# r mixed on the tokens, new products first, and new load and engine orders in a one-layer vision tower

### What is the reference?

```python
h = concat([cls_token, patchify(x) @ W.T + b]) + pos_enc          # 37 tokens an image, C = 256

# mixing, on a = layernorm(h); y = layernorm(a) * ln_w + ln_b
x_prev = pad(y[:, :-1])                                           # the token before, zero for the first
K = (y * mk + x_prev * (1 - mk)) @ Wk.T
V = (y * mv + x_prev * (1 - mv)) @ Wv.T
R = sigmoid((y * mr + x_prev * (1 - mr)) @ Wr.T)
S[t] = S[t - 1] * sigmoid(time_decay) + K[t]
h = h + a + (R * (S * exp(time_first) + K) * V) @ Wo.T

# feed forward; fp4(.) rounds blocks of 16 values to the FP4 grid times max|block| / 6
u = fp4(layernorm(h))
hid = silu(u @ fp4(w_gate).T) * (u @ fp4(w_up).T)                 # 704 wide
out = h + fp4(hid) @ fp4(w_down).T
```

### What was edited?

r is mixed on the tokens like k and v, so its scaled weights, the passes that made them and half of its products go, and one own part and one mixing pass for each group are added. In `embed` the product with the positions goes first, in `mix_out` the product with the residual. `gate_up` does the products with the high parts first and waits for the rests only before the products that read them. Part one of the gate and up weights and the positions are loaded ahead of the embedding's first weights, part two ahead of the second patches, the down weights ahead of the third patches. More units round in fused form, and all engines' lists and the banks' jobs have a new order. GpSimd and VectorE exchange some passes. The lists of VectorE and ScalarE are cut here.

```diff
@@ -82,10 +82,9 @@
 
 
 
-WEIGHT_MIXED = "r"
-TOKEN_MIXED = [kind for kind in "rkv" if kind not in WEIGHT_MIXED]
-
-FUSED = (6, 7, 16)
+TOKEN_MIXED = "rkv"
+
+FUSED = (6, 7, 8, 11, 13, 14, 15, 16)
 
 EPS = 1e-5
 
@@ -100,13 +99,13 @@
 STAT_BANK = 4
 
 BANK_JOBS = {
-    0: [("em", 0), ("wt", 1, 1), ("wt", 3, 1), ("gu", 0, 2), ("gu", 1, 1), ("ht", 0, 1), ("ht", 2, 0)],
-    1: [("wt", 0, 0), ("v", 1), ("wo", 2), ("dn", 0)],
-    2: [("wt", 0, 1), ("wt", 2, 0), ("xt", 0), ("gu", 0, 1), ("gu", 1, 0), ("gu", 2, 0), ("dn", 1)],
-    3: [("em", 1), ("zt", 1), ("v", 0), ("k", 1), ("wo", 1), ("xt", 2), ("ht", 0, 2), ("ht", 2, 1)],
-    5: [("zt", 0), ("wt", 1, 0), ("wt", 3, 0), ("dt", 2), ("gu", 2, 1), ("ht", 1, 2)],
-    6: [("em", 2), ("k", 0), ("wo", 0), ("xt", 1), ("dt", 0), ("ht", 0, 0), ("ht", 1, 1)],
-    7: [("r", 0), ("zt", 2), ("r", 1), ("wt", 2, 1), ("gu", 0, 0), ("dt", 1), ("gu", 1, 2), ("ht", 1, 0), ("dn", 2)],
+    0: [("em", 0), ("r", 0), ("wo", 0), ("gu", 0, 1), ("gu", 1, 2), ("ht", 0, 1), ("ht", 1, 1)],
+    1: [("wt", 0, 0), ("wt", 2, 0), ("wt", 3, 0), ("xt", 1), ("dt", 1), ("gu", 2, 1), ("ht", 2, 0)],
+    2: [("wt", 0, 1), ("k", 1), ("wo", 2), ("xt", 2), ("dn", 0)],
+    3: [("em", 1), ("zt", 2), ("wt", 2, 1), ("xt", 0), ("gu", 0, 2), ("dt", 0), ("ht", 1, 0), ("dn", 2)],
+    5: [("zt", 0), ("zt", 1), ("v", 0), ("wt", 1, 1), ("gu", 0, 0), ("dt", 2), ("ht", 0, 2), ("ht", 2, 1)],
+    6: [("em", 2), ("r", 1), ("v", 1), ("wt", 3, 1), ("gu", 1, 1), ("ht", 0, 0), ("dn", 1)],
+    7: [("k", 0), ("wt", 1, 0), ("wo", 1), ("gu", 1, 0), ("gu", 2, 0), ("ht", 1, 2)],
 }
 
 
@@ -167,8 +166,6 @@
         dn_nat = sb("dn_nat", [P, KC, INNER])
         w_t = sb("w_t", [P, FC, C])
         att_t = sb("att_t", [P, 4, KC, C])
-        own_w = sb("own_w", [P, 3, KC, C])
-        prev_w = sb("prev_w", [P, 3, KC, C])
         gu_t = [sb(f"gu_t{part}", [P, KC, 2 * INNER], F32R) for part in range(2)]
         dn_t = sb("dn_t", [P, IC, C])
 
@@ -241,7 +238,6 @@
         s_ln1 = [sem(f"ln1_step{j}") for j in range(TILES)]
         s_z = sem("normed_ready")
         s_mix = sem("mix_own_part_ready")
-        s_mixw = [sem(f"mixing_weights_{kind}_scaled") for kind in "kvr"]
         s_mixed = sem("mixed_ready")
         s_kv = [sem(f"kv_step{g}") for g in range(len(GROUPS))]
         s_bn3 = [sem(f"ln3_stats_step{j}") for j in range(TILES)]
@@ -288,17 +284,17 @@
                 sp.dma_start(dn_nat[:, :, :], w_down).then_inc(s_dn, 16)
 
             load_part(0)
+            load_part(1)
+            load_positions()
             load_embed(0)
             load_patches(0)
             load_embed(1)
-            load_positions()
-            load_part(1)
+            load_part(2)
             load_patches(1)
+            load_down()
             load_patches(2)
-            load_part(2)
             load_part(3)
             load_mixing()
-            load_down()
             for j in range(TILES):
                 bank, used = bank_of("dn", j)
                 sp.wait_ge(free[bank], used + 1)
@@ -390,35 +386,37 @@
                 scale_unit(nc.gpsimd, pool, u)
 
             constants()
-            back_by_m(0)
             selection()
+            round_by_m(0)
+            dequant(1)
             ln1_small(0)
-            back_by_m(1)
+            dequant(0)
             ln1_small(1)
-            dequant(1)
+            round_by_m(2)
             ln1_small(2)
-            round_by_m(2)
+            back_by_m(2)
+            dequant(2)
             round_by_m(3)
+            ln3_small(0)
             back_by_m(3)
             round_by_m(4)
-            ln3_small(0)
-            back_by_m(4)
             dequant(3)
             ln3_small(1)
+            back_by_m(5)
             ln3_small(2)
-            back_by_m(5)
+            dequant(7)
+            back_by_m(4)
             dequant(5)
-            back_by_m(8)
+            dequant(4)
+            dequant(8)
+            round_by_m(10)
+            round_by_m(9)
             back_by_m(9)
             dequant(9)
-            back_by_m(10)
-            dequant(10)
-            round_by_m(11)
-            round_by_m(13)
+            dequant(11)
+            dequant(13)
             dequant(12)
-            back_by_m(13)
-            round_by_m(14)
-            dequant(16)
+            dequant(14)
 
@@ -467,15 +465,6 @@
                                                scale=vec[:, 3, k:k + 1], bias=vec[:, 4, k:k + 1])
                 ins.then_inc(free[bank], 1)
 
-            def scale_weights(m):
-
-                act.wait_ge(s_att, 16)
-                act.wait_ge(s_prep, 1)
-                for k in range(KC):
-                    for w, share in ((own_w, vec), (prev_w, one_minus)):
-                        nc.scalar.activation(w[:, m, k, :], att_t[:, m, k, :], ACT.Copy,
-                                             scale=share[:, m, k:k + 1]).then_inc(s_mixw[m], 1)
-
             def own_part(g, m):
 
                 lo, hi = SPAN[g]
@@ -585,86 +574,87 @@
                                      banks[bank][0:rows, 0:(c1 - c0) * C], ACT.Copy).then_inc(free[bank], 1)
 
             load_vectors()
+            decay_tables()
+            magnitude(0)
             negative_identity()
-            magnitude(0)
-            decay_tables()
+            magnitude(1)
             first_factors()
-            weights_out(0, 0)
-            weights_out(0, 1)
-            magnitude(1)
             norm(0)
+            magnitude(2)
+            affine(0)
+            own_part(0, 2)
+            own_part(0, 0)
             residual(0)
-            affine(0)
-            own_part(0, 0)
-            own_part(0, 1)
-            scale_weights(2)
-            magnitude(2)
             norm(1)
             residual(1)
+            own_part(0, 1)
+            weights_out(0, 0)
+            affine(1)
+            weights_out(0, 1)
             receptance(0)
-            affine(1)
             magnitude(3)
             norm(2)
+            weights_rest(0, 0)
             residual(2)
             affine(2)
+            own_part(1, 2)
+            weights_rest(0, 1)
             own_part(1, 0)
+            magnitude(4)
             own_part(1, 1)
+            receptance(1)
             weights_out(1, 0)
             weights_out(1, 1)
-            magnitude(4)
-            receptance(1)
+            weights_out(2, 0)
+            weights_rest(1, 0)
+            x_norm(0)
+            weights_out(2, 1)
             silu_table()
-            weights_rest(0, 0)
-            weights_rest(0, 1)
-            weights_out(2, 0)
-            weights_out(2, 1)
-            x_norm(0)
             weights_rest(1, 1)
             magnitude(5)
             magnitude(6)
-            weights_rest(1, 0)
...
@@ -850,153 +840,148 @@
             block_scale(0)
             block_inverse(0)
             scaled(0)
-            magic(0)
-            round_by_m(0)
-            dequant(0)
             block_max(1)
             block_scale(1)
+            magic(0)
             others()
+            block_inverse(1)
+            scaled(1)
+            back_by_m(0)
+            magic(1)
+            round_by_m(1)
+            back_by_m(1)
+            block_max(2)
             embed_stats(0)
             embed_mean(0)
-            block_inverse(1)
+            block_scale(2)
             embed_variances(0)
-            scaled(1)
-            block_max(2)
-            magic(1)
-            block_scale(2)
-            round_by_m(1)
-            block_max(3)
+            block_inverse(2)
+            scaled(2)
+            block_max(5)
             embed_stats(1)
             embed_mean(1)
-            block_inverse(2)
+            magic(2)
+            embed_variances(1)
+            block_max(3)
+            mix(0, 2)
+            block_scale(5)
+            mix(0, 0)
             block_scale(3)
-            embed_variances(1)
-            scaled(2)
-            mix(0, 0)
+            block_inverse(3)
             embed_stats(2)
-            block_inverse(3)
+            scaled(3)
             embed_mean(2)
-            block_max(4)
             mix(0, 1)
             embed_variances(2)
-            magic(2)
-            block_scale(4)
-            scaled(3)
-            block_inverse(4)
-            block_max(5)
-            scaled(4)
-            magic(3)
-            back_by_m(2)
             scan(0)
             sum_and_key(0)
-            block_scale(5)
+            block_max(4)
             times_value(0)
+            block_scale(4)
             times_receptance(0)
+            block_inverse(4)
             block_inverse(5)
+            scaled(4)
+            mix(1, 2)
+            mixing_stats(0)
+            magic(3)
             mix(1, 0)
-            dequant(2)
+            mixing_mean(0)
+            scaled(5)
...
@@ -1024,18 +1009,20 @@
             def embed(j):
 
                 n = COUNT[j]
+                ps, done = take("em", j)
+                if j == 0:
+                    pe.wait_ge(s_select, 1)
```

(246 more changed lines are left out.)

5 lines of the change are left out of this document (1 added, 4 removed).

### What does the profiler show before the change?

The page is one execution under the profiler, slowest core; times in us unless marked ns, Lnnn a source line. Parts: engine busy times, 40 slices in busy tenths (PEclk is TensorE's granted clock), DMA queues, the critical chain, the costliest instruction groups (busy, mean ns, idle before and its releaser), DMA issues.

```text
span 71.1 us, 1189 instructions; the slowest of 8 cores (70.1 to 71.1 us)
## 1 busy us (share of the span) xinstructions
PE 62.0 (87%) x359; PEld 50.7 (71%) x359; DVE 54.1 (76%) x165; ACT 42.3 (60%) x101; POOL 33.2 (47%) x67
## 2 busy tenths in 40 slices
PE   0899599589997999999989949999999999999910
PEld 0899465377656979989865738798799798886500
DVE  0049435898999997999999957999989999993020
ACT  3500899409879797998197669464669365543000
POOL 5400056060599798704797925087337629201000
PEclk9999999999999999999999999999999999999996
DMA  0799999999600000000000000000000000002201
GB/s 0 198 185 257 276 273 323 321 346 338 259 36 6 0 5 0 9 0 0 0 0 0 9 0 0 0 0 0 0 0 0 0 0 0 0 9 63 70 5 37
DMA packets 2179, 5.38 MB, mean 76 GB/s; under 512 B 394, under 2 KB 892, under 8 KB 2044
## 3 DMA queue, kind: packets, MB, share of 16 engines
q1 hardware_dynamic: 2028, 5.29, 25.2%
q10 hardware_dynamic: 144, 0.01, 0.1%
HBM read 4.99 MB, written 0.30 MB: 74 GB/s over the span
## 4 chain that ended last, share of the span: by engine, by line
PE 42%; DMA 20%; DVE 15%; SPq 7%; ACT 5%; issue 4%; POOL 3%; DVEq 0%
DMA att_t<-in_w_mix 20%; PE bank L1131 17%; PE bank L1167 11%; SPq L271 3%; PE bank L1073 3%; POOL ln L331 3%; PE bank L1018 2%; DVE s_sb L784 2%; PE bank L1144 2%; SPq L275 2%; PE bank L1200 2%; DVE sk_sb L794 2%; DVE bank L805 1%; DVE mixed L774 1%; ACT own_w L476 1%
## 5 line engine op out<-in xcount | busy, mean ns | idle before, releaser
L1131 PE MATMUL bank<-gu_t,x_dqt 128*111 128x512 f32 (+5 forms) x60 | 12.9, 364 | 0.0
L1018 PE MATMUL bank<-ident 128*128 128x128 f32 x64 | 10.0, 311 | 2.1 <-POOL cst L340 2.0
L1018 PEld LDWEIGHTS bank<-ident 128*128 128x128 f32 x64 | 9.2, 222 | 2.8 <-POOL cst L340 2.0
L1131 PEld LDWEIGHTS bank<-gu_t,x_dqt 128*128 128x128 f32 (+2 forms) x60 | 9.7, 183 | 1.5
L1033 PE MATMUL bank<-w_t,patch_t 128*111 128x256 f32 (+2 forms) x36 | 8.7, 388 | 1.8 <-DMA patch_t<-in_patches 1.8
L319 POOL TENSOR_TENSOR gu_nat<-q_abs,gu_nat 128x768 f32<-128x768 bf16 (+1 forms) x3 | 4.5, 1487 | 9.6 <-DVE gu_nat L313 9.5
L1167 PE MATMUL bank<-dn_t,h_dqt 128*111 128x256 f32 (+5 forms) x36 | 8.8, 380 | 0.0
L1033 PEld LDWEIGHTS bank<-w_t,patch_t 128*111 128x111 f32 (+2 forms) x36 | 5.6, 165 | 4.2 <-DMA patch_t<-in_patches 2.2
L688 DVE TENSOR_REDUCE bank<-gu_nat 128x48 f32<-128x768 f32 (+1 forms) x4 | 3.6, 892 | 5.2 <-DMA gu_nat<-in_w_gate_up 5.2
L516 ACT ACTIVATE q_abs<-gu_nat 128x768 bf16<-128x768 f32 (+1 forms) x4 | 3.1, 787 | 6.4 <-DVE gu_nat L707 6.4
L1167 PEld LDWEIGHTS bank<-dn_t,h_dqt 128*111 128x111 f32 (+5 forms) x36 | 5.5, 165 | 1.6 <-issue 0.3
(11 more groups left out here) (109 smaller groups left out, 149.5 us busy)
## 6 DMA issues: line engine op xcount, KB each, us to landing
gu_nat<-in_w_gate_up SPq DMA_DIRECT2D x3, 384.0 KB, 9.6
att_t<-in_w_mix SPq DMA_DIRECT2D x1, 1024.0 KB, 14.2
w_t<-in_w_embed SPq DMA_DIRECT2D x2, 384.0 KB, 6.7
dn_nat<-in_w_down SPq DMA_DIRECT2D x1, 704.0 KB, 15.4
patch_t<-in_patches SPq DMA_DIRECT2D x1, 363.0 KB, 10.9
patch_t<-in_patches SPq DMA_DIRECT2D x1, 333.0 KB, 7.1
gu_nat<-in_w_gate_up SPq DMA_DIRECT2D x1, 256.0 KB, 11.4
patch_t<-in_patches SPq DMA_DIRECT2D x1, 192.0 KB, 11.1
```

Source lines behind the costliest of these rows:

```text
L1018: nc.tensor.matmul(banks[bank][:, 0:P], ident[:, :], ident[:, :], start=True, stop=True)
L1131: last = nc.tensor.matmul(both(ps[0:n, 0:2 * cn]), x_dqt[a][:, j, k, t0:t0 + n], both(gu_t[w][:, k, :])[:, :, c0:c0 + cn], start=(i == 0), ...
```

### What were the times without the change?

| | |
|---|---|
| median of 3 runs | 73.17 us (72.76 to 74.83) |
| profiled execution | 72.85 us, span 71.1 us |
| busy share of the span | PE 87%, DVE 76%, ACT 60%, POOL 47% |
| chain that ended last | PE 42%, DMA 20%, DVE 15%, SPq 7%, ACT 5%, issue 4%, POOL 3% |
| busy in 20 to 25 us, of 5.00 | PE 4.56, DVE 5.00, ACT 4.13, POOL 4.44 |
| busy in 42.5 to 50 us, of 7.50 | PE 7.50, DVE 6.96, ACT 4.56, POOL 3.92 |
| busy in 50 to 60 us, of 10.00 | PE 10.00, DVE 9.69, ACT 6.60, POOL 5.67 |
| busy in 60 to 67.8 us, of 7.80 | PE 7.74, DVE 4.29, ACT 2.37, POOL 0.99 |
| granted TensorE clock | 1.00 up to 67.8 us |

### What did the forecast say?

Bound by a chain across engines, not one engine, where the change acts; TensorE full from gate/up to 67.8 us. 73.2 - 2.3 (earlier norm) - 0.9 (filler and late passes) = 70.0 us, range 68.2 to 72.6.

### Did it help?

New time over old: 0.9728, so faster.

The changed kernel took 70.88 us (median of 4, 70.44 to 72.04), the kernel before 72.97 us beside it (72.51 to 74.83): a ratio of 0.9728, 95% interval 0.9677 to 0.978, so 2.0 us less (1.6 to 2.4). A ratio compares only executions in which no group of cores ran at a lower granted clock than the rest. The profiled execution has a span of 68.6 us.

The account below looks back on a forecast made before the run.

Parts of the forecast that it names:

- Mixing weights land 2.2 us later, k still starts at 22.6 and its scan at 24: First token group: down weights (704 KB) loaded ahead delay the mixing weights 2.2 us; scan still 4 us earlier.
- Of the 4 us gained at the first scan, 2.3 us remain at the second tile's norm: From first scan to second tile's norm (41.41 us): late patch loads and queued TensorE work leave 2.3 us of 4.
- VectorE mixes r for 0.76 and 0.63 us more, and gains over 1 us on balance: VectorE before gate/up: r's mixing adds 0.76 and 0.63 us; weight passes moved to GpSimd leave over 1 us net gain.
- r's new form takes 1.7 us of scalings and 2.2 us of products away: Ahead of the scans: four ScalarE scalings (1.7 us) and half of r's matrix products (about 1.0 and 1.2 us) go.
- Fillers and late passes give 0.9 us: Before and within gate/up: filler calls fall from nine to three; with late passes this saves 0.9 us.
- The rival, weights too late for gate/up: GpSimd's three more weight passes (1.66 us each) delay weights two and three: 75.0 us; slower by over 2% had 0.08.

### Why the time was right and half of the reasons were not

The forecast was 70.0 us and a gain of 3.2 us; measured were 70.88 us, 2.0 us less than before (1.6 to 2.4). Direction and range held. The sum had two terms, 2.3 us at the second tile's norm and 0.9 us behind it; in the profiled executions, which lie 2.48 us apart at the last sum, they measured 2.08 and 0.40 us.

**The main cause.** In the profiled executions the last sum starts 2.48 us earlier (65.74 against 68.22 us), and 2.27 us of that lies behind the scan of the second token group: from it to the last sum the kernel took 34.95 us before and 32.68 us after. It takes the new lists of the engines and the new order of TensorE's products together. Old lists and old products: 34.95 us. Old lists, new products: 34.93 us. New lists, old products: 36.04 us. Both new: 32.68 us. With the new lists, the form of r and the loads make no difference to this stretch: with r on weights again it stayed at 32.68 us, with the old loads at 32.69 us.

The first gate/up product starts 8.39 us behind the second scan instead of 10.00 us, which is 1.61 of the 2.27 us. By the traces this adds up from three steps. The turn of the first normed tile starts 0.75 us sooner (7.03 us behind the scan instead of 7.78). Its evacuation gains another 0.38 us (7.47 instead of 8.60): in the kernel before, ScalarE's norm of the second tile stood in the way; in the changed kernel that norm is over by then, and ScalarE waits for the turn. And gate/up follows 0.92 us behind the evacuation instead of 1.40 us, since it starts with the high parts and no longer waits for the tile's rest (the write of that rest now starts at 41.47 us, the products at 41.45 us). "Lists" stands here for the lists, the banks' jobs, the fused units and the passes exchanged between engines; which of these, or which single move, matters most was not tried. Moving only the first tile's evacuation ahead in the old kernel, without its late fillers, left 34.41 us.

**Mixing weights land 2.2 us later, k still starts at 22.6 and its scan at 24.** The two starts came out, at 22.47 and 24.29 us, but by another mechanism, so this was luck. The weights landed 1.2 us later, not 2.2 (at 21.6 against 20.36 us). They are now the last load to land; before, the down weights were, at 22.1 us, 1.7 us behind the mixing weights, and all loads together now end 0.5 us sooner. And k didn't start when the weights were there: TensorE was busy with the third tile's embedding and two turns until 22.46 us and took up k at once, and the scan at 24.29 us came up in VectorE's list with no wait ahead of it. The load of the mixing weights is not on the chain any more.

**Of the 4 us gained at the first scan, 2.3 us remain at the second tile's norm.** This step failed, and its number was right by luck. The norm came 2.08 us earlier, but the head start of 3.76 us at the first scan had shrunk to 0.21 us at the second, and the rest was made again behind it: the norm starts 6.27 us behind the second scan instead of 8.14 us. Its statistics are taken 0.8 us sooner, and GpSimd's last small product for it takes 0.29 instead of 1.10 us. In the changed kernel the norm is no longer on the chain to gate/up either. The head start went in part to the new mixing passes.

**VectorE mixes r for 0.76 and 0.63 us more, and gains over 1 us on balance.** The term was mis-sized and the balance had the wrong sign. All mixing passes took 2.5 us of VectorE before and 6.2 us after, not 3.9, because two of the twelve ran for 1.72 and 1.29 us. Up to the first gate/up product VectorE was busy for 33.6 us before and 34.7 us after. With GpSimd's roundings of two weight parts replaced by fills that read nothing, no mixing pass took over 0.40 us and the second scan came 0.8 us earlier on the same core. The waits shown by the engines don't reveal this: a held pass counts as busy. The Trainium skill, "SBUF — State Buffer", section "Who interferes with whom", says that a VectorE instruction with two SBUF inputs contends with a GpSimd instruction that reads SBUF, and not with one that only writes. The traces agree on both halves: 1.72 us beside a GpSimd rounding, 0.29 us at the shortest, and no slowing beside a fill. It also says that the order of issue decides which of the two blocks. The traces fit that too: both long mixing passes began while GpSimd's rounding was running, and in the kernel before GpSimd's one-column product, begun while VectorE ran a pass with two inputs in SBUF, took 1.10 us (0.19 us at its shortest).

**r's new form takes 1.7 us of scalings and 2.2 us of products away.** True in size, and not the reason for the gain over the kernel before. With r on weights again the changed kernel took 72.42 us, by the ratios to the kernel before 1.8 us more than the changed one; the 1.24 us of it that the trace shows lie ahead of the second scan. There the later mixing weights, the later patches and the held passes stand against it, and the second scan ended up only 0.2 us earlier. Of these only the held passes were priced, at 0.8 us at most; the others are a reading. Put into the old orders by itself, the new form made the kernel 9% slower (79.11 us).

**Fillers and late passes give 0.9 us.** This term failed. The fillers (products that nobody reads) stood on the chain, but taking them out shortened nothing: without its nine late ones the kernel before had the same 34.9 us behind the second scan at full clock, and 36.4 us on a core whose granted clock fell to 0.73. From the first gate/up product to the last sum the changed kernel gained 0.66 us (24.29 against 24.95 us), and 0.37 us of that is a shorter gap ahead of the last sum (0.46 us between the last product and it before, 0.09 us after). The chain books that gap as issue time of VectorE, in which it waited for nothing that the profile shows. The old kernel with r on tokens had the short gap as well, which is most of the 0.42 us that it gained behind its second scan (34.53 us); no cause was found.

**The rival, weights too late for gate/up (75.0 us).** It didn't occur: GpSimd was busy 35.8 us instead of 33.2 us, and no gate/up product shows a wait. But undoing parts showed how near a large loss was: with the old loads the changed kernel took 77.14 us, as VectorE's list then waits 5.51 us for weight part one, and with the old product order 73.92 us.

### What carries over to other kernels?

A step gained early is worth only what is left of it at the next point where all engines meet, so read the marks one after the other (here 3.8 us, then 0.2 us, then 2.1 us) and don't carry the first difference to the end. A start that comes at the forecast time can still have another cause: look at what the engine did just before it. Lists, loads and product order of a tuned kernel are one thing: by the ratios, undoing single parts cost 1.8, 3.3 and 6.5 us where the whole change gained 2.0 us, and two parts put into the old kernel alone made it slower. When an engine's pass takes several times its shortest duration, look at what the engine beside it reads at that moment before counting it as work.

### What did the runs show of the hardware?

- A VectorE pass that reads two tiles of SBUF and takes 0.29 us ran for 1.72 us beside a GpSimd pass of 1.71 us that reads SBUF, and at its own 0.29 us beside GpSimd fills of 0.73 us. The trace books the held time as VectorE's busy time.
- The clock that TensorE was granted fell where it had idled, and not alike on all cores. With the new products in the old kernel, one core idled 3.74 us ahead of the embedding, was granted 0.82 in 10 to 15 us, and its first twelve embedding records took 4.44 us; another idled 3.06 us, stayed at 1.00 and took 2.75 us. Without the late fillers, twelve gate/up records took 4.57 us on a core granted 0.73 and 3.05 us on one at 1.00, with TensorE busy for 3.47 and 3.44 of 5 us. A clock below 1.00 over a window is a time spent at 1.2 GHz among time at 2.4 GHz; 0.50, as in 30 to 35 us of the old kernel with r on tokens, is 1.2 GHz throughout.
- The landing of a load of 1,024 KB moved by 1.2 us when 704 KB were put ahead of it, where at 319 GB/s the whole transfer would be 2.2 us. The 704 KB had landed 1.7 us behind it before, and all loads together ended 0.5 us sooner after.
- One product on the rounded 32-bit data of gate/up leaves one record in the trace (60 records for 60 calls), one on the plain 32-bit data of the other products two.
